# Another global order of the steps, and other clock keepers, in a two-layer macaron block

## The edit

ORDER is another interleaving of the same 985 steps: every stream has the same steps in the same order of its own. KEEP names 13 steps instead of 11, and 19 keeper matmuls instead of 27. Two waits of TensorE ahead of the value projection `pv` are taken out.

```diff
--- before.py
+++ after.py
@@ -183,16 +183,16 @@
 
 
 ORDER = (
-    "ammmmmmmmammmmmmmmmmmhhmamtememememhwhemewmemwememwmememwehmhmehehmwwemtheeewmhememwmemwemegemwemmhm"
-    "mhmewmeeemwmehamehwmmhhhtmmhmemwemewmeemeemwhmwmhmhemwhemehewemmwemegeamewemmewmemtemwemmemwmeaemhwm"
-    "emwemewemegmewewemmhwemeemtemewemewmemwhmemwemmemwemgeemwhmmmhheewehmhewmamewemhewemewemetmhemwmemwm"
-    "ememwmeewmhemheawmehmeehwewmememewmhemwemgeewmmhetwmmhhhhhheewemheewehwmeewmeemewmegeemwemhewmmhwemm"
-    "KKQtQVweMeeMwMeewMegeweMeweMeweMeweMeweMeweeTQKwwMMgEEEMWMEMWWMMWEEEEMWWhWMEMhTVhMQKWhhEMWMEEESWWMEE"
-    "MWMMWWMEEMWTWMhEQKVEWhMWMEMWMEEEMWMEMSMEMWMhTEhEVQVhKhWEWWWMMMWWEEEWMMhWWMEMWMEMWMSTEMWMEEWMMKEWWEMV"
-    "hWWEEhQTWShhWEEMMWWMEEEhhhWWQKhMEWMEMWEMMWhEEhMWEMEWMMVTSEMMWWEMMWWEVhWEEEMWWWMEESTEEQKWWMMMWWWEEMWM"
-    "EMWMEEEEMWSEMQVKTWWWMWEEEMWMMWWMEEMWQKVSWWMEEVMMWWEEMTWMEEMWWMEMWMMEWMWSEEKOQEEWEMEMEMWMWVMTOWWMMOQM"
-    "OSEMKWWEEMEhWWMEMWWETWMEEMWMWMEMWEMWMEEEhEWWKVQTSEWWEMWMEEMWMMMWWMEWMEEEKVQVWEMMWWMEEEMWWTMMSWWWEMQK"
-    "EWEMMWEMMWEEEEEhVWSTWWWWMEEMWMWEMMWWMEEEMWSEEEEMWWWWThhhWWEEEEWEEEOhOEWWWWSEOhhOhWWWW"
+    "ammmmmmmmammmmmmmmmmmmmtmmmeehmmmaememhehehwmemhwemwmememmeewmhmehwemhwemewtehmmwememewhmeaeewmhmmhm"
+    "hewmemwememgehhhmhhemtwehmeewemewmemhehmhhehwmewmhmwmeamegemeweemwmhwemewmemmeewemmteewmememwmemwmew"
+    "memgeaemewmemwemwememmeewemewemmwemtemwemwmememwmeegmmhmmhhemhwemwmemhehwemewaeehtemwmemwemmmeheehwe"
+    "hmwemwhemhewmemememwewemewmheagemhhhhwhhewmememmhtemwehemwmememmwemhememmhewegemwemwmemwememeweeewtQ"
+    "eKweeweewMeweegMweeVMeweMewMeewMeweeVMweeMwMwgTKhQhEhMEhMWMEWMEEMWMMEWEMhhKQWVMEWTMhMEWWEMWMEMWEMWME"
+    "WhMEEhhVShhEMQKWTWEEMWMMWWMEMWMEEhEEWhhEWhhVhhEMWMQhhKShMWMEMWTEMWWMEMWWEMEWWWMEEEMWMSWThKQVWMEEEMWW"
+    "MEMWMEEEEEEMWWMMMWSQKVTWWWMEMWMEEMWWMESMEMWMMVKQTWWEEEMWMEMWEEMWWEMWWMEMWMEEEEMWWSTQKVWWMEEEEMWMWMMW"
+    "WMEEEEEMWWMEEMSKQVTWWWWMEEMWWMMWEEEKEMWWMEEMWWMMQSWWTMEEMWMMEWWEMVVOMEEEMWSMEEEMWOKOTQOMEMWWWWMMEhWW"
+    "WMEEMWMMEWMEESQKVThWWMEMWMEEMWWMEMWWMEEEEhVWSMEMWWTQhhWKEWEMEhEMWWMMMWWSMEEEEhhWWWMEEMWMhKQVTWWMEEMW"
+    "MWMEMWMEEEKWWMEMWMEQThVEMSEMMWWWMEEMWWWMEEMWWMEEEMWWWTSEEEEWWWWEEEEEESWWOOOOEEWWWWWWW"
 )
 LEFT = {letter: iter(steps) for letter, steps in streams().items()}
 PLAN = [next(LEFT[letter]) for letter in ORDER]
@@ -203,17 +203,19 @@
 BIAS_NO = {step[1]: n for n, step in enumerate([step for step in PLAN if step[0] == "bias"])}
 INT_NO = {step[1]: n for n, step in enumerate([step for step in PLAN if step[0] == "intadd"])}
 KEEP = {
-    ('gexp', 0, (0, 0)): 3,
-    ('gmax', 1, (5, 1)): 3,
-    ('gexp', 0, (5, 0)): 3,
-    ('gmax', 2, (4, 1)): 2,
-    ('gmax', 3, (2, 0)): 2,
-    ('gmax', 3, (6, 0)): 3,
-    ('gexp', 2, (8, 0)): 2,
-    ('gmax', 5, (7, 0)): 2,
-    ('gexp', 5, (0, 1)): 2,
-    ('gexp', 5, (3, 1)): 3,
-    ('gexp', 6, (0, 1)): 2,
+    ('gmax', 1, (7, 1)): 2,
+    ('gmax', 5, (1, 0)): 1,
+    ('gexp', 4, (6, 0)): 2,
+    ('gmax', 1, (4, 0)): 1,
+    ('gexp', 5, (1, 0)): 1,
+    ('gexp', 1, (6, 1)): 1,
+    ('gmax', 1, (0, 0)): 3,
+    ('gexp', 4, (5, 1)): 1,
+    ('gmax', 6, (0, 0)): 2,
+    ('gexp', 0, (7, 0)): 1,
+    ('gmax', 6, (2, 0)): 2,
+    ('gmax', 7, (8, 0)): 1,
+    ('gmax', 6, (8, 0)): 1,
 }
 KEEP_FIRST = 8, 11
 KEEP_LAST = 24
@@ -1435,8 +1437,6 @@
                         for half in range(2):
                             ins = te.matmul(slot[half], w16[:, ww], x16[:, xx, half_of(half)], start=part == 0, stop=part == 2)
                 if kind == "pv":
-                    pe.wait_ge(slot_dve, read("V", "xt", (4, key // NP), None))
-                    pe.wait_ge(w_split, 3)
                     x16, w16 = X1[:, key // NP], wqkv1[:, 2, :, tile(key % NP)]
                     for t in range(T):
                         for part, (ww, xx) in enumerate(PARTS):
```

## The computation

```python
x = x + 0.5 * int8_ffn(layernorm(x))           # x: (2, 1024, 128)
x = x + causal_attention_16_heads_of_8(layernorm(x))     # with rotary positions
x = x + 0.5 * int8_ffn(layernorm(x))
x = x + 0.5 * gated_ffn_384(layernorm(x))
x = x + causal_attention_16_heads_of_64(layernorm(x))
x = x + 0.5 * gated_ffn_384(layernorm(x))
```

## The kernel as it stood

| | |
|---|---|
| time, median of 3 runs | 797.5 us (794.67 to 798.07) |
| profiled execution | 794.67 us, span 792.9 us |
| TensorE busy (matmul) | 725.4 us, 91% |
| VectorE busy | 534.3 us, 67% |
| ScalarE busy | 454.2 us, 57% |
| GpSimd busy | 466.7 us, 59% |
| mean granted clock of TensorE | 0.972 |
| TensorE's part of the chain that ended last | 73% (VectorE 12%, ScalarE 9%) |

### One profiled run, no edit

How to read it: one execution, slowest core, us unless ns; L and a number is a source line. 1 busy time by engine, 2 the same in 40 slices (tenths; PEclk the granted TensorE clock), 3 DMA queues, 4 the chain that set the end, 5 groups by cost and what they waited for, 6 DMA issues and landing times.

```text
span 792.9 us, 21598 instructions
## 1 busy us (share of the span) xinstructions
PE 725.4 (91%) x9414; PEld 428.1 (54%) x9414; DVE 534.3 (67%) x739; ACT 454.2 (57%) x534; POOL 466.7 (59%) x367
## 2 busy tenths in 40 slices
PE   3668788898888899999999999999999999999997
PEld 1533445344444554566556566555666555656774
DVE  7698888988989585668775675645655565453337
ACT  2425677888776679555646545565534656646202
POOL 6817355024543200489979849885861898877530
PEclk9855999999999999999999999999999999999999
DMA  8000000000000000001101101100110010111110
GB/s 273 1 1 2 3 2 2 3 2 2 2 3 2 2 2 2 2 3 29 27 4 29 29 2 31 30 26 5 29 29 2 29 29 2 29 29 30 29 28 26
DMA packets 13225, 16.20 MB, mean 20 GB/s; under 512 B 3052, under 2 KB 10572, under 8 KB 13132
## 3 DMA queue, kind: packets, MB, share of 16 engines
q1 hardware_dynamic: 12556, 14.50, 6.3%
q10 hardware_dynamic: 576, 0.33, 0.1%
HBM read 13.26 MB, written 1.17 MB: 18 GB/s over the span
## 4 chain that ended last, share of the span: by engine, by line
PE 73%; DVE 12%; ACT 9%; issue 3%; POOL 2%; DMA 0%; ACTq 0%; DVEq 0%; POOLq 0%
PE ps L1272 19%; PE ps L1221 17%; DVE big L1085 7%; ACT Pr L708 7%; PE ps L1436 5%; PE ps L1192 5%; PE ps L1251 5%; PE ps L1475 3%; PE ps L1443 3%; PE ps L1393 2%; PE ps L1282 2%; PE ps L1387 1%; PE ps L1290 1%; PE ps L1262 1%; PE ps L1232 1%
## 5 line engine op out<-in xcount | busy, mean ns | idle before, releaser
L708 ACT ACTIVATE Pr<-ps,exp_scale 128x1024 f32<-128x1024 f32 (+1 forms) x285 | 277.4, 1029 | 136.4 <-PE ps L1272 69.3
L690 POOL TENSOR_TENSOR V0s<-V0s,Pr 128x1024 f32<-128x1024 f32 x77 | 181.3, 2354 | 95.0 <-PE ps L1221 65.5
L1116 DVE TENSOR_REDUCE mxb<-ps 128x8 f32<-128x1024 f32 (+1 forms) x154 | 173.7, 1151 | 85.0 <-PE ps L1272 55.4
L1085 DVE TENSOR_REDUCE big<-ps 128x8 f32<-128x1024 f32 (+1 forms) x164 | 171.7, 1089 | 28.3 <-PE ps L1251 22.4
L1272 PE MATMUL ps<-big 64*128 64x128 f16 (+2 forms) x2560 | 171.0, 260 | 0.2 <-ACT Pr L708 0.2
L1272 PEld LDWEIGHTS ps<-big 64*128 64x128 f16 x2560 | 92.6, 94 | 76.9 <-issue 28.8
L1251 PE MATMUL ps<-big 32*128 32x128 f16 (+2 forms) x1280 | 100.9, 274 | 26.6 <-DVE big L1085 13.8
L1221 PE MATMUL ps<-Pr,V1s 128*64 128x128 f32 (+2 forms) x960 | 112.8, 372 | 0.2 <-ACT Pr L708 0.2
L1251 PEld LDWEIGHTS ps<-big 32*128 32x128 f16 x1280 | 42.2, 95 | 102.2 <-ACT Pr L708 36.6
L690 POOL TENSOR_TENSOR acts<-acts,Pr 128x1024 f32<-128x1024 f32 x35 | 83.2, 2378 | 23.8 <-PE ps L1221 17.0
L1192 PE MATMUL ps<-Pr,V0s 128*18 128x128 f32 (+2 forms) x1280 | 78.5, 370 | 0.1
(11 more groups left out here) (242 smaller groups left out, 923.7 us busy)
## 6 DMA issues: line engine op xcount, KB each, us to landing
rec_b<-scratch_dram SPq DMA_DIRECT2D x30, 256.0 KB, 3.9
X<-in_x_dram SPq DMA_DIRECT2D x2, 256.0 KB, 3.4
big<-in_pick_rows_dram SPq DMA_DIRECT2D x2, 256.0 KB, 3.2
X<-in_x_dram SPq DMA_DIRECT2D x1, 512.0 KB, 5.3
rec_b<-in_w_q_dram SPq DMA_DIRECT2D x1, 512.0 KB, 6.0
XT<-in_w_k_dram SPq DMA_DIRECT2D x1, 512.0 KB, 6.8
XT<-in_w_v_dram SPq DMA_DIRECT2D x1, 512.0 KB, 7.4
wo_s<-in_w_o_dram SPq DMA_DIRECT2D x1, 512.0 KB, 8.3
```

The costliest lines, as they stand in the source:

```text
L690: g.tensor_tensor(dst, dst, src, ALU.add).then_inc(summed, 1)
L708: ins = a.activation(dst[:, part], src, func, scale=scale)
L1085: ins = v.tensor_reduce(maxima_of(mall[:, r, 2 * u:2 * u + 2][:, part], i), block_view(src, i), AX.X, ALU.max, negate=True)
L1116: ins = v.tensor_reduce(maxima_of(mxb[:, r][:, part], arg), block_view(src, arg), AX.X, ALU.max, negate=True)
```

## Timing with the edit

Change in run time: +1.2%.

The changed kernel takes 806.8 us (805.39 to 808.4, 4 runs) beside 797.4 us for the kernel before: the ratio is 1.0118, with a 95% interval of 1.0092 to 1.0145. It is 9.4 us slower, where 5.5 us faster was forecast, and outside the range.

A forecast was written before the change was run, and what follows sets the result against it. TensorE bounds 300 to 760 us; before, in grouped attention, the chain passes between VectorE's maxima, ScalarE's exponentials and TensorE. Sum: 797.5 - 2 (denser start) - 1 (keepers) - 2.5 (waits) = 792 us, range 783 to 802 us.

The forecast's parts named there:

- both orders keep TensorE busy without a gap after 300 us: From about 300 to 760 us TensorE is gapless at full clock with the same matmuls; under 1 us either way.
- TensorE's 26 us of waits in the group stage shrink by 2 to 3 us: Grouped attention, 76 to 280 us: the other order of exponentials, maxima and side steps cuts waits by 2 to 3 us net.
- a denser start of exponentials: From 65 to 75 us, where TensorE is the busy engine at half clock, it should give back 2 us.
- the 62 us up to which the prediction had called it free: From 40 us up to 62 us VectorE has no pause, so the slow clock there costs nothing.
- eight keeper matmuls fewer: Eight keepers of 379 ns each are at most 3.0 us, of which 1 us was counted on the path.
- The counter-case: Grouped attention: half clock for another 20 us and VectorE held up, ending at 803 us; slower by over 0.5% given 0.23.
- The removed waits ahead of the value projection: Ahead of the value projection: already satisfied by the waits of the query and key projections, so worth 0.

## Afterwards

### Why the prediction was wrong

**The main cause.** The slowdown comes from the new interleaving of the plan, not from the keeper matmuls (those whose result nobody uses). With the new order and the old keepers the kernel took 810.6 us, with the old order and the new keepers 795.8 us, beside 798.0 us. Most of the loss is made in the steps of groups 4 to 7 of the first attention. With the new order in those 147 steps alone (and their keepers) the kernel took 808.0 us beside 798.1 us; with the new order in the 252 steps ahead of them alone it took 798.4 us. The work from the turn of group 3's heads to the turn of the last group's heads, the same steps in both kernels, and then the rest (busy time of TensorE, weight loads, VectorE, ScalarE and GpSimd, granted clock, DMA share, GB/s), first in the kernel before:

```profile
194.70:319.40 124.70, 112.25 (x1645) 59.02 (x1646) 98.06 (x141) 94.38 (x112) 34.32 (x53) 1.00 0.01 2
319.40:792.90 473.50, 465.73 (x5749) 289.72 (x5749) 272.88 (x356) 242.11 (x270) 338.82 (x194) 1.00 0.08 21
```

and in the kernel with those 147 steps new:

```profile
197.00:333.00 136.00, 119.40 (x1641) 62.61 (x1646) 98.35 (x143) 95.27 (x110) 34.28 (x53) 0.94 0.01 2
333.00:806.50 473.50, 465.69 (x5750) 289.75 (x5749) 272.93 (x356) 242.19 (x270) 338.88 (x194) 1.00 0.08 21
```

This work takes 11.3 us more. TensorE is idle 16.60 instead of 12.45 us in it, 4.15 us more, and busy 7.15 us longer for the same matmuls (and two keepers more, of 379 ns) at a granted clock of 0.94 instead of 1.00. Behind it both kernels need the same 473.5 us, so nothing makes the loss good. (Another 2.3 us between the two traces lie ahead of group 3's heads, where the two kernels do the same: the traced execution of the kernel before is its fastest.) The idle time comes with longer waits for VectorE to read the row maxima out of PSUM: from 196 to 301 us 8.2 us in 17 waits, where the kernel before waits 1.3 us in 3. So waits and slow clock each have a part, the slow clock the larger one in this trace. No run changed one without the other, and whether the waits bring the clock down is argued, not shown.

**Where such a wait comes from.** VectorE and TensorE of the changed kernel, in order of time (start, duration, idle time before and its releaser):

```profile
201.72 1.23 DVE L1055 SCALAR_TENSOR_TENSOR X<-ps,X 128x1024 f32<-128x1024 f32 x1 [0.30 <-PE ps L1370]
202.98 1.65 DVE L1031 BATCH_NORM_STATS2 moments<-X 128x6 f32<-128x128 f32 x8
204.54 4.60 DVE L1087 TENSOR_REDUCE big<-ps 128x8 f32<-128x1024 f32 x4
```

```profile
205.90 0.53 PE L1253 MATMUL ps<-big 32*128 32x128 f16 x12 [1.24 <-DVE big L1087]
207.03 0.40 PE L1253 MATMUL ps<-big 32*128 32x128 f16 x8 [0.60 <-DVE big L1087]
...
208.07 0.61 PE L1253 MATMUL ps<-big 32*128 32x256 f16 x4 [0.42 <-DVE big L1087]
```

VectorE does 2.9 us of side work (the residual sum and the norm's moments) and then owes four reductions, 4.6 us, one behind the other. The banks come free one reduction at a time, and TensorE stands still 1.24, 0.60 and 0.42 us ahead of its next steps. Then the clock goes to half: from 207 to 210 us it averages 0.67 in this kernel, as full and half speed mix. The new order has its next four steps of maxima 2 to 10 steps behind this norm, the old one 6 to 16. That this nearness makes the wait was not tried.

**That both orders keep TensorE busy without a gap after 300 us, so that under 1 us comes from there.** This step failed. With only the pair stage in the new order the kernel took 802.8 us beside 798.0 us; from 301 to 760 us TensorE was idle 6.6 us, where the kernel before is idle 1.4 us. The largest gaps lie where one attention goes over into the other: from 320 to 340 us it was busy 16.77 of 20 us, waiting for the first exponentials of the pairs (1.1 us), for the scaled heads of the groups (1.0 us) and for the copy of a group's weighted sums (0.8 us):

```profile
320.00:340.00 20.00, 16.77 (x209) 10.26 (x205) 13.32 (x23) 8.67 (x10) 7.54 (x15) 1.00 0.01 2
```

```profile
PE ps L1221 <- ACT V0s L708: 1.1, 1, 1.1
PE ps L1363 <- DVE acts L1100: 1.0, 1, 1.0
PE ps L1428 <- ACT Pr L715: 0.8, 1, 0.8
```

The first fence is a window of that kernel, the second its longest waits from 301 to 345 us. There the kernel before waits only 0.4 us, for the pairs' exponentials. A little earlier, where the new sequence begins, TensorE of that kernel waits 1.5 us for a DMA:

```profile
296.10 0.40 PE L1251 MATMUL ps<-big 32*128 32x128 f16 x8 [1.49 <-DMA big<-big]
```

The two halves together, 7.2 us with the new order in the group stage and 4.8 us with it in the pair stage, are more than the 9.4 us of the whole change, so the shares are approximate. A stretch that is full in one order says that this order fills it, not that every order does. Which steps cause this half stays open. In the changed kernel, with the 69 steps of the transition back in the old sequence the time was 812.5 us, and with the 23 side steps of the second batch back in their old places 815.2 us; both are slower than the change, and each repair made a new gap elsewhere.

**That TensorE's 26 us of waits in the group stage shrink by 2 to 3 us.** This was the central term, and it failed: it went the other way. Between 25 and 300 us the waits on the maxima went from 13.8 to 24.3 us, those on the exponentials and at the keepers from 12.5 to 8.9 us, together from 26.3 to 33.2 us. Since other waits shrank, all idle time there grew by only 2.6 us; what changed more is the clock, 0.87 instead of 0.93 in this stretch, and the sum has it only as a gain of 2 us. The forecast had no reading of the new order behind this number; it took a rearrangement for a gain.

**That a denser start of exponentials gives back 2 us of slow clock at 65 to 75 us.** This step failed too: from 60 to 80 us the clock was 0.50 instead of 0.61, and VectorE was busy 18.06 instead of 16.34 us. Yet this loss does not last: with only the first 252 steps new, which have the same start (0.50 from 60 to 80 us), the kernel took 798.4 us. So slow clock is cheap there even beyond the 62 us up to which the prediction had called it free.

**That eight keeper matmuls fewer bring 1 us.** Right in sign and near in size: with the new keepers in the old order the kernel took 795.8 us, 2.2 us less (interval 0.6 to 3.8 us).

**The counter-case, that fewer keepers let the clock fall and denser side steps hold up VectorE, at 803 us.** It had the direction and one cause right: the clock did fall, and TensorE did wait longer on VectorE. But the clock did not fall because of the keepers. With the new order and all 27 old keepers the clock was 0.956 and the time 810.6 us. In the changed kernel 2 x (1 - 0.953) x 805.3 = 75.7 us are at half speed, in the kernel before 2 x (1 - 0.972) x 792.9 = 44.4 us.

The Trainium skill, "TensorE: Matmul & The Clock Gate", Part 1, says that the gate has two states, 1.2 and 2.4 GHz; the trace agrees, as every level it records is full or half. The same page's Terms puts the penalty at about the throttled time times one minus the granted share; by that, as an estimate, 31 us more at half speed would be about 16 us. The whole change measured 9.4 us (12.4 us between the two profiled executions), and the early part of the slow time cost nothing, so here it is an upper bound.

**The removed waits ahead of the value projection** were never run by themselves; the forecast of 0 is neither shown nor refuted.

### What to carry to other kernels

In a plan that four engines follow in step, what counts is each engine's debt at each point, not the total work. Where the trace here showed a new wait, VectorE had 2.9 us of side work and then four reads of PSUM in a row; it is a place to look at first, though no run moved that work alone. Single blocks of steps put back in their old places did not show what they cost, since both such repairs cost 6 to 8 us more. Joining the two plans where their finished work agrees did show where the loss is made, though the parts add up to more than the whole. To compare two orders, measure from one finished piece of work to the same piece in the other kernel, and not between fixed times: between the same two turns of heads the difference was 11.3 us, and behind them nothing. And a stretch that is full in the old order has no immunity under the new one.

### What was not expected of the hardware

The granted clock fell to half with no gap of TensorE above 1.24 us near it and the engine busy 80 to 86% of each 20 us (200 to 240 us of the changed kernel). Repeated executions of the same kernel have different mean clocks, and their time follows: of 41 executions of the kernel before, the 14 at a mean clock of 0.970 or more took 796.9 us on average, the two at 0.957 and 0.959 took 802.66 and 801.47 us. Not all slow clock costs time: the kernel with the first 252 steps new ran mostly at 0.956 to 0.961, and as fast as the kernel before at 0.963 to 0.970. At the same mean clock the two orders still differ: seven executions of the changed kernel at 0.962 took 804.6 us on average, six of the kernel before at 0.963 or 0.964 took 799.1 us. Keepers placed ahead of the falls removed those between 100 and 125 us, but from 196 to 301 us left the clock at 0.92.
